# A graph-attention layer with sparse neighbours: the order of adjacency loads, scans and ScalarE copies changed, and TensorE given extra multiplications

### Which function is being tuned?

```python
mask = adj.astype(jnp.float32) + jnp.eye(n, dtype=jnp.float32)
q = (h @ Wq.T + bq).reshape(n, N_HEADS, D_K)
k = (h @ Wk.T + bk).reshape(n, N_HEADS, D_K)
v = (h @ Wv.T + bv).reshape(n, N_HEADS, D_K)
scores = jnp.einsum('nhd,mhd->hnm', q, k) / jnp.sqrt(jnp.float32(D_K))
scores = jnp.where(mask[None, :, :] == 0, jnp.float32(-1000000000.0), scores)
attn = jax.nn.softmax(scores, axis=-1)
ctx = jnp.einsum('hnm,mhd->nhd', attn, v).reshape(n, D_MODEL)
attn_out = ctx @ Wo.T + bo
h1 = _layer_norm(h + attn_out, ln1_g, ln1_b)
ff = jax.nn.relu(h1 @ W1.T + b1) @ W2.T + b2
h2 = _layer_norm(h1 + ff, ln2_g, ln2_b)
```

### What was edited?

Five things. The loads of adjacency tiles 4 and 5 are issued after the table has been written, and the loads behind them are reordered. VectorE's scan of tile 5 and the first masks move from ahead of position 0 to between the two halves of tile 0's products. Scans (and checks) 8 and 9 both stand in position 2, the later ones one position earlier each, and position 8 keeps one. On ScalarE the copy of Q for the next position stands behind the exponential, and the exponential behind the first half of the relu (at position 2 both stand ahead of it). TensorE multiplies ones by ones into banks not in use: 24 times ahead of position 0, 28 times after position 0, 8 times in the last position ahead of its transposes.

```diff
+TAIL_WARM = 8
+FILLERS = (24, 28)
-BEHIND = {0: (6,), 1: (7,), 2: (8,), 3: (9,), 4: (10,), 5: (11,), 6: (12,), 7: (13,), 8: (14, 15)}
+BEHIND = {0: (6,), 1: (7,), 2: (8, 9), 3: (10,), 4: (11,), 5: (12,), 6: (13,), 7: (14,), 8: (15,)}
...
+            for r in range(TABLE_PARTS):
+                sp.wait_ge(table_written[r], 16 * T // TABLE_PARTS)
             load_adj(4)
             load_adj(5)
-            for r in range(TABLE_PARTS):
-                sp.wait_ge(table_written[r], 16 * T // TABLE_PARTS)
+            landed(4)
+            load_adj(6)
+            landed(5)
             for c in range(2):
                 sp.dma_start(w1[:, :, bass.ts(c, FF // 2)],
                              w_1.rearrange("(k p) n -> p k n", p=P)[:, :, bass.ts(c, FF // 2)]).then_inc(w1_in, 16)
-            landed(5)
-            load_adj(6)
+            landed(6)
+            load_adj(7)
             sp.wait_ge(w1_in, 48)
             for c in range(2):
                 sp.dma_start(w2[:, bass.ts(c, FB // 2)],
                              w_2.rearrange("(k p) n -> p k n", p=P)[:, bass.ts(c, FB // 2)]).then_inc(w2_in, 16)
-            landed(6)
-            load_adj(7)
             for r in range(2):
                 sp.dma_start(ln2[:, r], ln_rows[2 + r:3 + r, :].to_broadcast([P, D])).then_inc(w2_in, 16)
-            sp.wait_ge(w2_in, 64)
+            landed(7)
             load_adj(8)
...
+            def keep_warm(dst, count):
+                for n in range(count):
+                    mm(dst[:, 0:P], ones[:], ones[:], start=True, stop=True)
+
+            keep_warm(bank[WO_BANK], WARM)
...
+            keep_warm(bank[FF2_BANK + 1], FILLERS[0])
             pe.wait_ge(q_done, T)
...
                     second_layer(p - 1, 6, FB)
+                    keep_warm(bank[CTX_BANK], TAIL_WARM)
                     turn_norm(p)
...
                 if p < ITEMS:
                     turn_norm(p)
+                if p == 0:
+                    keep_warm(bank[FF2_BANK + 1], FILLERS[1])
...
-                if j != LONG - 1 and j + 1 < ITEMS:
-                    place_q(j + 1)
                 if 0 <= j - 1 < ITEMS:
                     spread_1(j - 1)
                 if j > POOL_ROOTS:
                     guess_roots(j)
-                if SCANNED_BY < j < LONG:
+                if j == 2:
                     exponent(j)
-                if j == 2:
+                    place_q(j + 1)
                     act.wait_ge(b1_fold_ready, 1)
+                if 0 <= j - 2 < ITEMS:
+                    relu(j - 2, 0)
+                    relu(j - 2, 1)
+                if j < LONG and j != 2:
+                    exponent(j)
+                    if j + 1 < LONG:
+                        place_q(j + 1)
...
-                if 0 <= j - 2 < ITEMS:
-                    relu(j - 2, 0)
-                    relu(j - 2, 1)
-                if j <= SCANNED_BY:
-                    exponent(j)
...
-            for t in range(3, EARLY):
+            for t in range(3, EARLY - 1):
                 scan(t)
-            masks(0, 0, EARLY)
...
                                         prod[:, 0:FIRST].rearrange("p s (h d) -> p (s h) d", d=DK), AX.X, ALU.add)
+                        scan(EARLY - 1)
+                        masks(0, 0, EARLY)
                     dve.wait_ge(gathered[r], 16 * (NBRS * (t // GATH_RING + 1) - late))
```

More of the change, by code:

```diff
@@ L601, in _ @@
             pe.wait_ge(ones_ready, 1)
-            for n in range(WARM):
-                mm(bank[WO_BANK][:, 0:P], ones[:], ones[:], start=True, stop=True)
+            def keep_warm(dst, count):
+                for n in range(count):
+                    mm(dst[:, 0:P], ones[:], ones[:], start=True, stop=True)
+            keep_warm(bank[WO_BANK], WARM)
             for t in range(T):
```

### What did one profiled run look like?

How to read it: one execution, slowest core, us unless ns; L and a number is a source line. 1 busy time by engine, 2 the same in 40 slices (tenths; PEclk the granted TensorE clock), 3 DMA queues, 4 the chain that set the end, 5 groups by cost and what they waited for, 6 DMA issues and landing times.

```text
span 280.4 us, 4717 instructions
## 1 busy us (share of the span) xinstructions
PE 242.2 (86%) x1508; PEld 209.3 (75%) x1508; DVE 218.4 (78%) x294; ACT 162.9 (58%) x478; POOL 168.7 (60%) x192
## 2 busy tenths in 40 slices
PE   8999999109799999999999689999989699999580
PEld 6444577008699998988988679899989599999570
DVE  0576593599969999999999999986999989793302
ACT  1131179732359879779679755766664667651640
POOL 6860027777877887877778488887877774000001
PEclk9999999757589999999999999999999999999897
DMA  6999988978974766866863435346646332000000
GB/s 194 349 398 404 398 319 307 350 237 283 335 247 119 262 189 224 281 158 219 262 191 105 127 88 148 112 133 198 209 102 194 99 103 53 2 1 19 21 21 18
DMA packets 31497, 52.45 MB, mean 187 GB/s; under 512 B 6954, under 2 KB 12846, under 8 KB 31356
## 3 DMA queue, kind: packets, MB, share of 16 engines
q1 hardware_dynamic: 18264, 27.54, 30.1%
q0 software_dynamic: 10480, 19.86, 23.0%
q10 hardware_dynamic: 2726, 4.73, 4.7%
HBM read 60.70 MB, written 6.42 MB: 239 GB/s over the span
## 4 chain that ended last, share of the span: by engine, by line
PE 42%; DVE 32%; issue 13%; POOL 7%; ACT 4%; POOLq 0%; DVEq 0%; ACTq 0%
PE psum L695 10%; PE psum L614 10%; PE psum L681 9%; DVE sc L1213 7%; DVE prod L1202 7%; DVE idx L1130 7%; POOL gath L491 6%; PE psum L663 6%; PE psum L671 2%; DVE pv L1258 2%; PE psum L603 1%; PE psum L628 1%; DVE half L1271 1%; ACT hid L926 1%; PE psum L595 1%
## 5 line engine op out<-in xcount | busy, mean ns | idle before, releaser
L491 POOL DMA_INDIRECT gath<-kv_table,idx x112 | 116.4, 1039 | 56.5 <-issue 29.4
L681 PE MATMUL psum<-h_t,w 128*128 128x128 f32 x544 | 68.8, 280 | 1.2 <-ACT h_t L1002 1.2
L681 PEld LDWEIGHTS psum<-h_t,w 128*128 128x128 f32 x544 | 66.5, 196 | 2.5 <-ACT h_t L1002 1.6
L695 PE MATMUL psum<-w,hid 128*128 128x256 f32 x272 | 62.4, 381 | 4.4 <-ACT hid L926 4.4
L695 PEld LDWEIGHTS psum<-w,hid 128*128 128x128 f32 x272 | 50.3, 190 | 11.5 <-ACT hid L926 5.3
L663 PE MATMUL psum<-eye,pv 128*128 128x128 f32 x288 | 37.5, 288 | 16.2 <-DVE pv L1258 16.1
L663 PEld LDWEIGHTS psum<-eye,pv 128*128 128x128 f32 x288 | 34.8, 150 | 17.8 <-DVE pv L1258 11.1
L926 ACT ACTIVATE hid<-psum,b_fold 128x128 f32<-128x128 f32 x136 | 38.1, 371 | 9.0 <-PE psum L681 8.6
L877 ACT ACTIVATE squares<-adj_ring,minus_half 128x2048 f16<-128x2048 int32 x16 | 31.9, 1996 | 16.1 <-DMA adj_ring<-in_adj_dram 15.9
L1213 DVE TENSOR_REDUCE sc<-prod 128x64 f32<-128x2048 f32 x17 | 38.9, 2286 | 0.6
L1258 DVE TENSOR_TENSOR pv<-gath,psum 128x2048 f32<-128x2048 f32 x16 | 36.6, 2287 | 1.1
(11 more groups left out here) (150 smaller groups left out, 284.3 us busy)
## 6 DMA issues: line engine op xcount, KB each, us to landing
adj_ring<-in_adj_dram SPq DMA_DIRECT2D x64, 256.0 KB, 7.3
kv_table<-gath ACTq DMA_DIRECT2D x16, 256.0 KB, 6.0
gath<-kv_table SPq DMA_DIRECT2D x13, 256.0 KB, 2.9
w<-in_w_dram SPq DMA_DIRECT2D x4, 512.0 KB, 6.8
out_dram<-outs SPq DMA_DIRECT2D x16, 128.0 KB, 2.9
gath<-kv_table,idx POOLq DMA_INDIRECT x112, 4.1
xt<-in_x_t_dram SPq DMA_DIRECT2D x3, 512.0 KB, 10.2
wkvq<-in_w_kvq_dram SPq DMA_DIRECT2D x3, 256.0 KB, 4.2
```

The source lines that it names most:

```text
L491: pool.indirect_dma_start(dst, None, table, bass.IndirectOffsetOnAxis(ap=ids, axis=0), bounds_check=N - 1, oob_is_err=False).then_inc(done ...
L681: last = mm(bank[FF1_BANK + f // HALF_FB][:, bass.ts(f % HALF_FB, P)], w1[:, k, bass.ts(f, P)], h1_t[:, k], start=f % HALF_FB == 0 and k = ...
L695: last = mm(dst, hid[:, f], w2[:, f], start=False, stop=f == FB - 1, skip_group_check=True)
```

### How long did it take before?

| what | value |
|---|---|
| time, median of 3 (lowest to highest) | 282.32 us (281.16 to 282.81) |
| profiled execution: time, span | 282.17 us, 280.4 us |
| busy of the span: TensorE, VectorE, ScalarE, GpSimd | 86%, 78%, 58%, 60% |
| 17 to 33 us: TensorE busy, DMA | 16.00 of 16.00 us, 399 GB/s |
| 52 to 62.9 us: TensorE, VectorE busy, granted TensorE clock | 0.16, 10.63 of 10.90 us, 0.51 |
| 84 to 155 us: TensorE, VectorE busy | 67.13, 68.92 of 71.00 us |
| 155 to 250 us: TensorE, VectorE busy | 88.81, 86.07 of 95.00 us |

### What was predicted before the run?

Bounds: first gathers and VectorE until about 75 us, VectorE from 84 to 155, then mostly TensorE. Terms +0.4, -1.5, even, -2 and -1 sum to -4.1 us: 278.2 us, 8 times in 10 between 275.0 and 281.6.

### Faster or slower?

Change in run time: +0.64%.

The changed kernel takes 283.99 us (283.74 to 284.35, 5 runs) against 281.81 us before (281.16 to 282.81, 5 runs). The ratio is 1.0064 with a 95% interval of 1.0045 to 1.0084: it is 2.2 us slower. The profiled spans are 282.2 us after and 280.4 us before.

The account below looks back on a forecast made before the run.

Parts of the forecast that it names:

- The step that failed: After position 0: 28 multiplications, up to 6.1 us ahead of position 1's sum, start earlier and double its speed: even.
- Gathers 2.5 us earlier, then scan 5 on VectorE's path, +0.4 us: Start: gathers 2.5 us earlier, but scan 5 (2.29 us) and masks (0.6 us) move onto VectorE's path: +0.4 us.
- A second scan in position 2 fills a wait, position 8 is shorter, -1.5 us: Position 2: second scan fills VectorE's 2.14 us wait for an exponential; position 8 loses a 2.29 us scan: -1.5 us.
- The delay of ScalarE by the second check: Position 2: ScalarE's second check delays its chain a little, counted within the -1.5 us for the second scan.
- Relu ahead of the exponential from position 9 on, -2 us: Positions 9 to 15: TensorE loses waits of about 0.5 us each; half kept, -2 us.
- Eight multiplications in the last position, -1 us: Last position: 8 fillers shorten idle time before 32 multiplications, 5.47 us to 3.8 at full clock; -1 of 1.7 us counted.
- The strongest way to the other side: Gathers land no earlier, scan 5 costs 2.9 us, half-clock fillers hold up position 1 by 3 us more: 284 us.

### Why was the prediction wrong?

The forecast was 278.2 us, 4 us faster; the kernel became 2.2 us slower, 283.99 us. The main cause is the 28 multiplications of ones after position 0. With them left out and all else of the change kept, the kernel took 278.99 us, against 283.99 with them and 282.15 before; added alone to the kernel before, they made it 291.41 us. In the changed kernel they occupy TensorE from 75.94 us for 7.87 us, and position 1's sum of slots, ready to start there, ends 5.94 us later than before.

The step that failed is the one that called these multiplications even: that they would start earlier than the sum and that its doubled speed would pay for them. Put at nothing, they cost 5 us. The rest of the change gave 3.2 of the 4.1 us that the other steps had been added up to. The failed step had three faults.

- Size. It took 0.22 us for one multiplication from the sum of slots, whose 16 transposes are 16 instructions. A product of ones by ones in f32 appears as two instructions; 28 made 56. The trace of before already had the 10 warming products of the start as 20 instructions. From 76.1 to 78.9 us, at a granted clock of 0.50, 14 of the 56 took 2.80 us; at that rate all would have been 11.2 us (an estimate). They were 7.87 us because the clock rose on the way, as the prediction had expected: from 78.9 to 83.6 us it was 0.99, and 44 took 4.70 us (those under way at 78.9 us count in both stretches). That is still 1.8 us more than the 6.1 us that it had allowed for at half clock.
- Place. It held that they would start earlier than the sum had done. The sum had started at 76.32 us, right behind position 0's transposes; the multiplications stand in the same place and started at 75.94.
- Arithmetic. The faster sum could give back only its own length: 3.51 us became 1.91, 1.6 us, against 6.1 us of multiplications.

So the multiplications filled no wait. In the kernel before, TensorE waits 2.07 us for position 0's normalised rows and then goes through four transposes to the sum without a pause:

```profile
75.41 0.69 PE L704 MATMUL psum<-eye,xn 128*128 128x128 f32 x2 [2.07 <-ACT xn L987]
75.89 0.63 PE L595 MATMUL psum<-eye,xt 128*128 128x128 f32 x2
```

The order of the instructions placed the multiplications after that wait, not inside it. What the sum needs from VectorE was ready: `weigh`, VectorE's multiplication that ends a position and feeds the sum, had started for position 1 at 70.98 us in the changed kernel and takes 2.29.

The other steps, point by point:

- Gathers 2.5 us earlier, then scan 5 on VectorE's path, +0.4 us. The gathers started 2.0 us earlier and the first half came 3.1 us earlier; with the scan and the masks between, VectorE was 0.3 us ahead at position 0. Right within 0.7 us.
- A second scan in position 2 fills a wait, position 8 is shorter, -1.5 us. In the kernel without the 28 the wait of 2.14 us is gone, and from `weigh` of position 2 to that of position 8 VectorE needs 66.93 us where it needed 69.28: 2.35 us. The mechanism was right and the size too small. In the changed kernel the multiplications made the wait again, 2.90 us in spite of the scan.
- The delay of ScalarE by the second check, which the prediction had allowed for, does appear in the changed kernel: two checks from 92.06 to 96.24 us stand ahead of ScalarE's copy of position 1's rows, and VectorE waits 0.91 and 0.74 us at position 3. In the kernel without the 28, which has both checks too, both waits are absent.
- Relu ahead of the exponential from position 9 on, -2 us. TensorE's waits for relu from 155 us to the last positions fell from 4.4 to 3.1 us, and between positions 8 and 16 VectorE's chain became 0.8 us shorter (94.21 us for 95.01). The term was sized at more than double: there are few such waits (4 before, 3 after), not one in each position. That the order of relu and exponential did this was not tested alone.
- Eight multiplications in the last position, -1 us. It was 1.63 us: 3.84 us for 5.47, with the granted clock at 1.00 where it had been 0.50 and 0.67. In that place TensorE does wait, and the multiplications (1.95 us) ended 0.29 us before the normalised rows came. The four profiles of kernels with the 8 all show 3.84 us, the two without 5.47.
- Not foreseen: the 32 one-column products that fold the bias b2 into the first layer ran at half clock in the profile after the change, 6.83 us where they had taken 5.48, and VectorE waited 2.38 us for them. It does not take the added multiplications for that: without the 24 ahead of position 0 and without the 28 it happened too (6.82 us). Without the 28, the medians with and without the 24 are 278.99 and 278.92 us.

The strongest way to the other side had been named as 284 us, by the multiplications holding up position 1 and scan 5 costing its time. The multiplications held it up by twice the 3 us named, scan 5 cost nothing net, and the other steps won back some: that the time came out at 284 us all the same is luck. A slower kernel had been given a chance of 0.12.

On the clock itself the rows show it granted at 0.50 in the first part of the multiplications and at 0.99 in the later part. The Trainium skill, TensorE: Matmul & The Clock Gate, Part 1 (The HAM clock gate), states this as a rule: in its words, "the default state is throttled, and activity releases the throttle". Within the 56 instructions the trace agrees, with 0.50 and then 0.99. Ahead of them it does not: TensorE was busy for 2.00 of 2.00 us in each stretch from 68 to 76 us, by its records, and the clock stayed at 0.50.

### What carries over to other kernels?

Filling instructions are free only inside a wait of their own engine: find in the timeline what the engine runs next after them and when that was ready, and put them ahead of the wait, as many as end before it does. Here 28 behind the wait cost 5 us, and the 32 instructions behind 8 inside one took 1.63 us less. As full clock is twice half clock, the most that a warmer clock gives back is half of the work that would follow at half clock (here 1.6 us of a 3.5 us sum), so compare that with the length of the filling, counted in instructions of the same kind in the trace and not in calls of the program. A bundle of five edits can hide a gain: without the 28 multiplications this one was 3.2 us faster than before.

### What was unexpected in the hardware?

The clock can fall while TensorE is busy by its records, whose ends are modelled. In the kernel before it stood at 1.00 from 66 to 68 us, and fell during the 32 products that fold the bias b2, whose results are one column wide. Stretches of the kernel before (stretch, its length, TensorE's busy us and instructions, granted clock, share of DMA, GB/s):

```profile
66.00:68.00 2.00, 1.44 (x10) 1.00 1.01 354
68.00:70.00 2.00, 2.00 (x18) 0.83 0.96 323
70.00:72.00 2.00, 2.00 (x11) 0.50 1.01 352
```

The engine was busy for 2.00 of 2.00 us in the second and third of these. The kernel after had 0.50 in all three, also when busy:

```profile
66.00:68.00 2.00, 1.44 (x5) 0.50 0.85 250
68.00:70.00 2.00, 2.00 (x10) 0.50 1.01 379
70.00:72.00 2.00, 2.00 (x11) 0.50 1.07 393
```

The same instructions met either clock in the profiles of these kernels: the 32 products of b2 took 4.61 us in the profile of the kernel without the 28, 4.71 us in that of the old kernel with the 28, and 6.82 us in that of the kernel without either filling. The Trainium skill, TensorE: Matmul & The Clock Gate, Part 1, says that the point of the change shifts from run to run, since the watch on the engine's activity is free-running; each kernel here has a single profile, so no run here shows it.

The executions of one kernel spread, too: without the 28 the five took 276.22 to 279.38 us. The shortest has the highest mean granted clock, 0.969 against 0.954 to 0.962 for the others. The five runs of the changed kernel, at 0.954 to 0.961, stay within 0.6 us of each other. That the clock makes the spread of some 3 us is argued from this and was not shown.
